# First stage: VectorE's order of normalizing and summing, an early clear of a frame, and an early table load

### What does this kernel compute?

```python
ln = layernorm(latents, ln_l_g, ln_l_b)
q = ln @ Wq.T
kv = jnp.concatenate([xn @ Wkv.T, ln @ Wlkv.T], axis=1)
k, v = (kv[..., :INNER], kv[..., INNER:])
q, k, v = (split_heads(q), split_heads(k), split_heads(v))
qn = rmsnorm(q, qn_g) * SCALE       # 4 heads of 64
kn = rmsnorm(k, kn_g)
```

### Which lines change?

In VectorE's loop, `normalize(s - 1)` now comes ahead of `sum_squares(s)`. Ahead of the loop, the clear of `VV` moves from behind the statistics of tile 4 to the start, and the input of tile 1 is normalized ahead of the statistics of tile 2. On ScalarE, a one-column activation that waits only for the identity matrix comes ahead of the first real one. No other engine's list changes.

```diff
+        warmed = sb("warmed", [P, 1])
...
+                a.wait_ge(id_loaded, 16)
+                a.activation(warmed[:], ident[:, 0:1], ACT.Identity)
                 a.wait_ge(cols_loaded, 16)
                 a.wait_ge(gqs_ready, 1)
                 latents(0)
...
                 v.memset(C[:], 0.0).then_inc(cleared, 1)
+                v.memset(VV[:], 0.0).then_inc(frame, 1)
                 tile_stats(0)
                 v.wait_ge(cols_loaded, 16)
                 v.tensor_scalar(gqs[:], gq, -(HD0 ** -0.5), None, ALU.mult).then_inc(gqs_ready, 1)
                 tile_stats(1)
                 norm(0)
+                norm(1)
                 tile_stats(2)
-                norm(1)
                 tile_stats(3)
                 norm(2)
                 tile_stats(4)
-                v.memset(VV[:], 0.0).then_inc(frame, 1)
                 v.wait_ge(frame, 1)
                 for s in range(NT + 2):
                     if s + 5 < NT:
                         tile_stats(s + 5)
                     if s + 3 < NT:
                         norm(s + 3)
+                    if 0 < s <= NT:
+                        normalize(s - 1)
                     if s < NT:
                         sum_squares(s)
-                    if 0 < s <= NT:
-                        normalize(s - 1)
```

### What does the profiler show before the change?

One profiled execution on the slowest core, in us unless ns is written; L12 is line 12 of the kernel. 1 busy time (PEld: TensorE's weight loads), 2 busy tenths in 40 slices (PEclk: granted clock), 3 DMA queues, 4 the chain that ended last, 5 costly groups with the idle time before them and its releaser, 6 DMA issues. The chain is left out here.

```text
span 3098.9 us, 53976 instructions
## 1 busy us (share of the span) xinstructions
PE 2914.5 (94%) x18140; PEld 1919.1 (62%) x18141; DVE 1750.9 (56%) x4996; ACT 1470.1 (47%) x4052; POOL 704.2 (23%) x896
## 2 busy tenths in 40 slices
PE   8979999996999997999969999999999999999997
PEld 4547777774666665777736566565656656556564
DVE  5546666664222226777757375564746547464664
ACT  5546666662111114666636364462635536364462
POOL 5511222111000004333123032231413213131221
PEclk9989999998999998999989999999999999999999
DMA  4472322231000002111030111102011110111102
GB/s 129 128 256 71 100 69 91 71 108 33 24 22 24 22 10 66 34 41 41 12 109 10 48 36 45 54 10 76 8 43 55 52 33 10 41 57 52 33 11 74
DMA packets 154230, 171.17 MB, mean 55 GB/s; under 512 B 34081, under 2 KB 142933, under 8 KB 149749
## 3 DMA queue, kind: packets, MB, share of 16 engines
q1 hardware_dynamic: 149173, 149.38, 16.2%
q0 software_dynamic: 4800, 18.49, 1.7%
HBM read 104.72 MB, written 54.71 MB: 51 GB/s over the span
## 5 line engine op out<-in xcount | busy, mean ns | idle before, releaser
L2710 DVE CUSTOM_DVE_ANT_0 s_SBE<-s_SC,s_mask,s_rn 128x256 f32<-128x256 f32 (+1 forms) x512 | 208.0, 460 | 153.0 <-issue 153.0
L2473 ACT ACTIVATE s_SBE<-s_SBE,s_nm 128x256 f32<-128x256 f32 (+1 forms) x512 | 248.3, 490 | 86.7 <-DVE s_nm L2710 86.5
L2098 POOL TENSOR_TENSOR s_rn<-s_ssm,s_mhalf 128x16 f32<-128x16 f32 x66 | 191.6, 2904 | 381.5 <-DVE s_ssm L2618 381.5
L1688 ACT ACTIVATE s_E<-s_SC,s_mn 128x154 f32<-128x154 f32 x512 | 193.9, 391 | 138.3 <-DVE s_mn L1735 138.3
L1246 PE MATMUL s_A<-gate_up,s_XT 128*128 x560 | 254.8, 598 | 2.8 <-ACT s_XT L1299 2.8
L2169 PE MATMUL s_QK<-s_wqkv,s_XTA 128*128 128x512 f32 x528 | 255.1, 612 | 1.0 <-DMA s_wqkv<-in_wqkv 1.0
L943 ACT ACTIVATE s_E<-s_E,s_pm 128x1178 f32<-128x1178 f32 x128 | 162.4, 1270 | 46.0 <-DVE s_pm L1069 46.0
L1305 ACT ACTIVATE s_SG<-s_A 128x512 f32<-128x512 f32 x70 | 41.8, 597 | 296.2 <-PE s_A L1246 296.1
L838 PE MATMUL s_T<-ident,s_E 128*128 128x128 f32 (+1 forms) x1280 | 178.3, 278 | 1.4 <-ACT s_E L943 1.1
L1316 DVE COPY s_HT<-s_T 128x512 f32<-128x512 f32 x70 | 48.4, 691 | 222.8 <-PE s_T L1261 222.8
L838 PEld LDWEIGHTS s_T<-ident,s_E 128*128 128x128 f32 (+1 forms) x1280 | 135.9, 137 | 61.5 <-ACT s_E L943 49.8
(11 more groups left out here) (321 smaller groups left out, 6445.8 us busy)
## 6 DMA issues: line engine op xcount, KB each, us to landing
scratch_regions<-s_zero SPq DMA_DIRECT2D x32, 516.0 KB, 5.4
s_w<-in_w SPq DMA_DIRECT2D x9, 1368.0 KB
s_wqkv<-in_wqkv SPq DMA_DIRECT2D x8, 1536.0 KB, 7.1
s_X<-in_x SPq DMA_DIRECT2D x64, 128.0 KB, 2.6
gate_up<-in_gate_up SPq DMA_DIRECT2D x8, 1024.0 KB, 19.2
scratch_x<-s_X SPq DMA_DIRECT2D x64, 128.0 KB, 2.1
s_wo<-in_wo SPq DMA_DIRECT2D x9, 512.0 KB, 7.2
s_X<-scratch_regions SPq DMA_DIRECT2D x35, 129.0 KB, 2.1
```

The lines of the kernel that those rows point to most:

```text
L1688: a.activation(E[:, g % 2, k, i * NCTX:(i + 1) * NCTX], SC[g % 2][:, k, i * NCTX:(i + 1) * NCTX], ACT.Exp, scale=-1.0, bias=mn[:, g % 2, 2 ...
L2098: gp.tensor_tensor(rn[:, n % 2, :, :].rearrange("p h a -> p (h a)"), ssm[:], mhalf[:], ALU.pow).then_inc(rn_ready.sem, 1)
L2473: ins = a.activation(E[:, g % 2, h, keys], SM[:, g % 2, h, keys], ACT.Exp, scale=-1.0, bias=nm[:, g, h:h + 1], accum_out=den[:, g, h:h + 1])
L2710: ins = v.tensor_tensor_reduce(SM[:, g % 2, h, skip:], SC[:, h % 2 * 512 + h // 2 * 2 * P + skip:h % 2 * 512 + (h // 2 + 1) * 2 * P], mask ...
```

### How long did it take before?

| what | value |
| --- | --- |
| device time, median of 3 runs | 3099.08 us |
| the profiled execution: its own time, its span | 3100.69 us, 3098.9 us |
| PE, DVE, ACT, POOL busy, share of the whole span | 94%, 56%, 47%, 23% |
| first stage: start of TensorE's last turn of queries and keys | 168.19 us |
| first matmul of the next stage's scores, which waited for a load | 184.94 us |
| TensorE busy from 31 to 65 us, granted clock there | 30.86 of 34.00 us, 1.00 |

### Faster or slower?

New time over old: 0.9948, so faster.

The changed kernel took 3083.32 us (median of 6 runs, 3081.90 to 3085.73) against 3099.41 us of the kernel before on the same chips (6 runs, 3097.89 to 3101.96): 16.1 us less, a ratio of 0.9948 with a 95% interval of 0.9935 to 0.9961. The prediction was 3087.6 us, with a range down to 3084.5. The direction was right, the gain was larger than its range allowed.

The account below looks back on a forecast made before the run. The prediction took TensorE's plain first-stage steps to be held by a loop through three engines. It summed 10 us from the loop and 1.5 from the start: 3099.1 - 11.5 = 3087.6 us, range 3084.5 to 3091.5.

Parts of the forecast that it names:

- 10 from the loop: First stage's loop: 14 plain steps lose 11.0 us to the wait; less 1 us for returning waits, 10 us gained.
- this loop: First stage's plain steps: TensorE held by a loop through three engines, 4.26 us a step, 0.79 us of it TensorE idle.
- the size of a plain step without the wait: First stage: with the new order TensorE's own work, 4.26 - 0.79 = 3.47 us, sets the plain step.
- The microsecond taken off for waits that come back: First stage: VectorE's new loop of 3.3 us fits by only 0.2 us; near context work some wait returns, 1 us off.
- The start's 1.5 us: Start: clear leaves the list before the first sum, normalizing tile 0 precedes the second; third product some 1.5 us earlier.
- a gain in this stage goes to the end whole: End of the first stage: a barrier ends it, so the whole gain, 11.5 us, goes to the end.
- the early table load: Start: it moves the first products, but the third waits for VectorE, so nothing more was counted for it.
- The rival: First stage: GpSimd's power delays normalizing and sum, step stays near 4.2 us, only start gained: 3097.5 us; within 0.2% 0.09.

### Why the direction was right and the predicted gain too small

The forecast was 11.5 us less, 10 from the loop and 1.5 from the start; 16.1 us were measured. A plain step below is a step of the first stage without context work; 14 plain steps waited in the kernel before.

**The main cause is the order of two instructions in VectorE's loop.** In the kernel before, the product of tile s+1 needed the PSUM bank that normalizing tile s-1 frees, and that stood behind the sum of squares of tile s, which needs tile s's own product. With only these two swapped the kernel took 3083.76 us against 3098.34, ratio 0.9954 (0.9937 to 0.9970); with all the other edits and the old order it took 3097.81 us, ratio 0.9996 (0.9986 to 1.0005). The prediction had this loop right, and that 14 plain steps carry it: from the fourth product to the last the kernel before took 136.31 us and the swap alone 121.81, 14.50 us less, where the forecast had 10.

**The step that failed is the size of a plain step without the wait.** The prediction took the 4.26 us of a step, subtracted the row's idle time of 0.79 us, and called the 3.47 us that are left TensorE's own work; so it had the 14 steps lose 11.0 us. Measured, the step is 3.24 us. Idle time on TensorE is counted from the end of the bar of the last instruction, and that end lies later than the moment from which the next one could have run. The trace of the kernel before showed this in a step where nothing waits, with context matmuls behind the turns of queries and keys (start and length in us):

```profile
45.84 1.88 PE L326 MATMUL s_QK<-s_wl,s_LT 128*128 128x512 f32 x4
47.56 1.03 PE L333 MATMUL s_VB<-s_wl,s_LT 128*128 128x256 f32 x4
48.43 0.38 PE L318 MATMUL s_ZT<-ident,s_Z 128*128 128x128 f32 x2
48.65 0.60 PE L341 MATMUL s_TQ<-ident,s_QKn 128*128 128x128 f32 x4
49.08 1.03 PE L379 MATMUL s_CA<-s_wv,s_CT 96*128 96x256 f32 x4
```

The four turns have a bar of 0.60 us, but the next group starts 0.43 us after them; the values have a bar of 1.03 us and are followed after 0.87. So the row hides 0.60 - 0.43 = 0.17 us of waiting. The rest is at the other end: the product behind a wait has a bar of 1.95 us, without one 1.88, and its values follow after 1.79 us (74.75 to 76.54) instead of 1.72. From start to start the sum comes out: product 1.72 us (45.84 to 47.56), values 0.87, input's turn 0.22, queries' and keys' turn 0.43, together 3.24 us. Taken so, the term would have been 14 x (4.26 - 3.24) = 14.3 us instead of 11.0. From before to changed the 14 steps measured 0.94 to 1.02 us less each, 13.7 us together; the rest of the 14.5 us is in steps with context work, up to 0.08 us each. The Trainium skill, Perfetto Trace Analysis, section Tensor Engine Instruction, says that the profiler estimates a TensorE instruction's end instead of observing it; the 0.60 us bar beside 0.43 us of spacing agrees.

**The microsecond taken off for waits that come back was not needed.** The prediction expected the new loop, in which VectorE waits for GpSimd to raise the sums to the power -1/2, to cost about 3.3 us a step and to be felt near context work. In the changed kernel it measured 3.24 us, from normalizing at 71.88 to normalizing at 75.12: 0.60 us to the sum's start, 0.96 to the power's, 1.64 for the power, 0.04 to the next normalizing. That is just what TensorE needs. Normalizing keeps a lead over the product that needs it: it ended 4.03 us ahead of the product at 65.80 us and 0.60 us ahead of the next, and a step with context work renews the lead (3.80 us at 79.61). The margin was as thin as predicted, though: in three plain steps the lead was down to 0.14 or 0.15 us, as behind the waits of the kernel before, and the product has the longer bar, as here:

```profile
51.70 1.96 PE L327 MATMUL s_QK<-s_wl,s_LT 128*128 128x512 f32 x4
```

These three steps still took 3.24 to 3.26 us, and the one wait of TensorE for normalizing that the changed kernel shows is the 1.1 us ahead of the third product. The plain step and this microsecond make 14.5 - 10 = 4.5 us of the 4.6 us that the forecast fell short.

**The start's 1.5 us came out in VectorE's list and isn't resolved at the end.** The prediction expected the third product 1.5 us earlier, as the clear of the frame leaves the list and normalizing tile 0 moves ahead of the second sum. From the start of tile 4's statistics to the third product it is 6.78 us in the kernel before and 4.95 us in the changed kernel, 1.83 us less; with the order in the loop alone it is 6.19, with the start's edits alone 5.49. So this step held. But the moment at which the list gets tile 4's input isn't fixed: its statistics began anywhere from 12.26 to 14.02 us in six profiled executions, as much of a spread as the edits save. And the prediction left out the clock: the third product came 2.17 us earlier and the fourth 3.85, because in the kernel before the granted clock was 0.62 of full speed from 19.38 to 23.90 us, behind a wait of 2.19 us, and stayed at 1.00 in the changed kernel behind one of 1.05.

What of this reaches the end stays open. The start's edits alone gave 0.5 us there, with an interval across no change; beside the new order they gave 0.4 us by the two medians (3083.76 - 3083.32), or 1.5 us when each is set against the kernel before as timed beside it (14.6 and 16.1 us less). The prediction's step that a gain in this stage goes to the end whole isn't shown for such small amounts: from the next stage's first scores to the end the six executions took 2911.3 to 2914.0 us, with nothing changed there. That the early table load counts for nothing was right as far as one run shows: without it the kernel took 3082.32 us.

**The rival**, that GpSimd's power would hold the step near 4.2 us, didn't come: the power did land on VectorE's path (waits of 0.9 us), and in one step it ended at 71.84 us, after the squares of the next tile (71.56), which the prediction had the other way round; but a whole loop through it fits into TensorE's step.

### What carries over to other kernels?

When an in-order engine holds work for an older tile behind work for the newest one, and the older work is what frees a buffer, put the older work first; here that took 0.94 to 1.02 us off each of 14 plain steps. What a wait on TensorE is worth is read from start to start, by comparing a step that waits with groups that follow each other without a wait, not from the idle time of the row, which was 0.79 us where 1.02 was to be had. Then work out the new loop from start to start as well: here both came to 3.24 us, so by these sums shortening TensorE's list alone, or VectorE's loop alone, would gain nothing more in plain steps; no run tried it.

### What did the runs show of the hardware?

The granted clock at the third product went with the wait ahead of it: in the six profiles it held at full speed (2.4 GHz) behind waits of 0.88, 1.05 and 1.77 us, and fell to half (1.2 GHz) behind 2.19, 2.90 and 2.98 us. The Trainium skill, TensorE: Matmul & The Clock Gate, Part 1, says that a hardware monitor sets the clock by how busy the engine has been; these six cases agree. The fall came at 18.1 us with the clear put back, 1.1 us before the product started, and in the kernel before at about 20.2 us, 0.8 us after its product had started. From the third product to the fourth it then took 5.75 to 7.02 us instead of 4.18 or 4.19, so the cost of a wait at the start isn't only its own length. No run changed the wait by itself, so it isn't shown that the wait alone decides.

At the very start the clock's column can't be relied on: in all six profiles it gives 1.00 from 7 to 12 us, while the first product took 3.07 to 3.62 us and later ones 1.88 us.

The loads at the start varied as much as the edits there saved: without the early table load and with it, with the same loads issued in the same order, tile 4's statistics began at 13.00 and 12.26 us, and with the start's edits alone at 14.02.
